# Third stage: three wide PSUM slots in one ring, exponentials of two heads at a time, query packing begun by ScalarE

### What is the reference?

```python
def _L1_xattn_ref(memory, query, seq_mask, b):
    H = NUM_HEADS                     # 8
    depth = UNITS // H                # 256 // 8 = 32
    Q = _split_heads(query, H) * depth ** (-0.5)
    k_mem, v_mem = jnp.split(memory, 2, axis=2)
    K = _split_heads(k_mem, H)
    V = _split_heads(v_mem, H)
    logits = jnp.einsum('bhqd,bhkd->bhqk', Q, K) + b[0]
    mask = seq_mask.astype(jnp.float32)[:, None, None, :]
    logits = logits + -1e+30 * (1.0 - mask)
    weights = jax.nn.softmax(logits, axis=-1)
    out = jnp.einsum('bhqk,bhkd->bhqd', weights, V)
    ...

    x = x + _L0_xattn_ref(_layernorm(x, axis=-1), ctx_2048, ...)
    x = x + _L0_ffn_ref(_layernorm(x, axis=-1), ...)
    x = x + _L1_xattn_ref(ctx_2048, _layernorm(x, axis=-1), mask_BxS2_ik0, L1_xattn_b)
    x = x + _L1_ffn_ref(_layernorm(x, axis=-1), ...)
```

### Which lines change?

- The order list is now called `FILL`. Queries are turned one step ahead of the keys, `S11` and `S15` move one step later, and the second block of maxima is turned in step 7 behind `S15`.
- There are three PSUM slots of 1024 columns, taken in turn by everything: the list's units and the logits, of which two heads fill one slot (`cross`). The two 512-column tensors are gone.
- One exponential covers the two heads of a slot, 128x1024. Waits on the former logit tensors become waits on the slots.
- TensorE multiplies the values of the step before between the two logit pairs, and no longer behind them.
- `pack_queries` is begun by ScalarE, in step 2 behind the second exponential; SyncE begins the rest.
- The ones of `kT` are filled by GpSimd; the second and third fill come behind the first reciprocal root. TensorE waits for them only ahead of the first logits.
- In odd groups the statistics of the next batch move from step 5 to step 1, its normalisation from step 7 to step 6, and GpSimd's root from the group's end to behind its first addition. The second split of the maxima comes behind step 7's units.

```diff
@@ -1312,38 +1312,32 @@
 
 
 
-    UNITS = [
+    FILL = [
         [("S", 1, 0), ("S", 1, 1), ("S", 1, 2)],
-        [("K", 2, 0), ("S", 1, 3), ("S", 1, 4)],
-        [("Q", 2, 0), ("S", 1, 5), ("S", 1, 6)],
+        [("Q", 2, 0), ("S", 1, 3), ("S", 1, 4)],
+        [("K", 2, 0), ("S", 1, 5), ("S", 1, 6)],
         [("S", 1, 7), ("S", 1, 8), ("S", 1, 9)],
-        [("T", -1, 0), ("S", 1, 10), ("S", 1, 11)],
-        [("M", 1, 0), ("S", 1, 12), ("S", 1, 13)],
-        [("S", 1, 14), ("S", 1, 15)],
-        [("M", 1, 1)],
+        [("T", -1, 0), ("S", 1, 10)],
+        [("M", 1, 0), ("S", 1, 11), ("S", 1, 12)],
+        [("S", 1, 13), ("S", 1, 14)],
+        [("S", 1, 15), ("M", 1, 1)],
     ]
     FIRST = -2
     TOTALS = {4: 0, 6: 1, 8: 2, 10: 3}
 
-    def units(G, kt):
-        return [(kind, G + ahead, n) for kind, ahead, n in UNITS[kt] if 0 <= G + ahead < N]
-
+    def fill(G, kt):
+        return [(kind, G + ahead, n) for kind, ahead, n in FILL[kt] if 0 <= G + ahead < N]
+
+    def tile(G, kt):
+        return G * MT + kt
+
+    SLOTS = 3
     place = {}
     for G in range(FIRST, N + 1):
         for kt in range(MT):
-            for unit in units(G, kt):
-                place[unit] = (len(place) % 2, len(place) // 2)
-
-    def tile(G, kt):
-        return G * MT + kt
-
-    def logit_slot(G, kt, e):
-        n = tile(G, kt) * GH + e
-        return n % 2, n // 2
-
-    def exps(G, kt):
-
-        return logit_slot(G, kt, GH - 1)[1] + 1
+            cross = [("X", G, kt * 2 + pair) for pair in range(2)] if 0 <= G < N else []
+            for unit in cross[:1] + fill(G, kt)[:1] + cross[1:] + fill(G, kt)[1:]:
+                place[unit] = (len(place) % SLOTS, len(place) // SLOTS)
 
     def wait(eng, semaphore, value):
 
...
@@ -1386,15 +1380,13 @@
         pvs, sms, o = sb("pvs", [P, S]), sb("sms", [P, S]), sb("o", [P, QT, GD])
         rden = sb("rden", [P, QT, GH])
 
-        slot = [es.enter_context(nc.psum_tensor(f"c_slot{i}", [P, SLOT], F32)) for i in range(2)]
-        st = [es.enter_context(nc.psum_tensor(f"c_st{i}", [P, S], F32)) for i in range(2)]
+        slot = [es.enter_context(nc.psum_tensor(f"c_slot{i}", [P, SLOT], F32)) for i in range(SLOTS)]
         pv = es.enter_context(nc.psum_tensor("c_pv", [P, S], F32))
         sm = es.enter_context(nc.psum_tensor("c_sm", [P, S], F32))
 
         const_done, ones_done, b_loaded, x_loaded, mask_loaded = sem("const_done"), sem("ones_done"), sem("b_loaded"), sem("x_loaded"), sem("mask_loaded")
         k_loaded, v_loaded, r_loaded = ([sem(f"{n}_loaded{g}") for g in range(GROUPS)] for n in "kvr")
-        slot_full, slot_free = [sem(f"slot_full{i}") for i in range(2)], [sem(f"slot_free{i}") for i in range(2)]
-        st_full, st_free = [sem(f"st_full{i}") for i in range(2)], [sem(f"st_free{i}") for i in range(2)]
+        slot_full, slot_free = [sem(f"slot_full{i}") for i in range(SLOTS)], [sem(f"slot_free{i}") for i in range(SLOTS)]
         kh_done, qh_done = sem("kh_done"), sem("qh_done")
         k_packed, q_packed = [sem(f"k_packed{i}") for i in range(3)], [sem(f"q_packed{i}") for i in range(3)]
         chain, stats_done, rstd_done, xn_done = sem("chain"), sem("stats_done"), sem("rstd_done"), sem("xn_done")
@@ -1410,6 +1402,19 @@
         x3_dram = x3.rearrange("b (t p) (g c) -> b g p t c", p=P, g=GROUPS)
         x_dram = x2.rearrange("b (t p) d -> b p t d", p=P)
         mask_dram = mask.rearrange("b (t p) -> b p t", p=P)
+
+        def pack_queries(eng, X):
+            i, n = place["Q", X, 0]
+            eng.wait_ge(qh_done, X + 1)
+            for e in range(GH):
+                own = slice(e * DH, (e + 1) * DH)
+                for part in (0, 2):
+                    eng.dma_start(qT[X % 3][part * DH:(part + 1) * DH, e, :].bitcast(F32), qh[own, :].bitcast(F32)
+                                  ).then_inc(q_packed[X % 3], 16)
+            eng.wait_ge(slot_free[i], n + 1)
+            for e in range(GH):
+                eng.dma_start(qT[X % 3][DH:2 * DH, e, :].bitcast(F32),
+                              ql[e * DH:(e + 1) * DH, :].bitcast(F32)).then_inc(q_packed[X % 3], 16)
 
         block = es.enter_context(nc.Block())
...
                 if G + 4 < N:
                     load_k(G + 4)
-                if G + 2 < N:
-                    pack_queries(G + 2)
                 if G % 2 == 0 and 2 <= (G + 4) // 2 < batches:
                     load_x((G + 4) // 2)
...
 
             def add_pair(G, j):
                 c = tile(G, 2 * j + 1)
-                pool.wait_ge(st_free[1], exps(G, 2 * j + 1))
+                for kt in (2 * j, 2 * j + 1):
+                    for pair in range(2):
+                        i, n = place["X", G, kt * 2 + pair]
+                        pool.wait_ge(slot_free[i], n + 1)
                 wait(pool, sums_done, G * PAIRS + j - 1)
                 nc.gpsimd.tensor_tensor(ps[j % 2][:, :, :], pT[(c - 1) % RING][:, :, :], pT[c % RING][:, :, :], ALU.add
                                         ).then_inc(ps_done, 1)
 
+            pool.wait_ge(const_done, 7)
+            nc.gpsimd.memset(kT[0][SPLIT:DEEP, :, :].bitcast(F32), 1.0).then_inc(ones_done, 1)
+            pool.wait_ge(ones_done, 1)
             root(0)
+            pool.wait_ge(rstd_done, 1)
+            for i in (1, 2):
+                nc.gpsimd.memset(kT[i][SPLIT:DEEP, :, :].bitcast(F32), 1.0).then_inc(ones_done, 1)
+            pool.wait_ge(ones_done, 3)
             root(1)
             for G in range(N):
                 for j in range(PAIRS):
                     add_pair(G, j)
-                if G % 2 and (G + 3) // 2 < batches:
-                    root((G + 3) // 2)
+                    if j == 0 and G % 2 and (G + 3) // 2 < batches:
+                        root((G + 3) // 2)
 
 
         @block.tensor
...
                 else:
                     turn_back(X)
 
-            def logits(G, kt, e):
-
-                i, n = logit_slot(G, kt, e)
-                if kt == 0 and e % 2 == 0:
-                    pe.wait_ge(m_rows, G * 2 + e // 2 + 1)
-                elif kt == 0:
-                    j, turned = place["M", G, e // 2]
-                    pe.wait_ge(slot_free[j], turned + 1)
-                wait(pe, st_free[i], n)
-                nc.tensor.matmul(st[i][:, :], kT[G % 3][0:DEEP, e, kt * P:(kt + 1) * P], qT[G % 3][0:DEEP, e, :],
-                                 start=True, stop=True).then_inc(st_full[i], 1)
+            def cross(G, kt, pair):
+
+                if kt == 0 and G < 3:
+                    pe.wait_ge(ones_done, G + 1)
+                if kt == 0:
+                    i, turned = place["M", G, pair]
+                    pe.wait_ge(slot_free[i], turned + 1)
+                out, full = acquire(("X", G, kt * 2 + pair))
+                for h in range(2):
+                    e = 2 * pair + h
+                    mm = nc.tensor.matmul(out[:, h * S:(h + 1) * S], kT[G % 3][0:DEEP, e, kt * P:(kt + 1) * P],
+                                          qT[G % 3][0:DEEP, e, :], start=True, stop=True)
+                mm.then_inc(full, 1)
 
             def weighted_values(G, kt):
 
-                pe.wait_ge(st_free[1], exps(G, kt))
+                for pair in range(2):
+                    i, n = place["X", G, kt * 2 + pair]
+                    pe.wait_ge(slot_free[i], n + 1)
                 if kt == 0:
                     pe.wait_ge(v_loaded[G % 2], (G // 2) * 16 + 16)
...
                 mm.then_inc(sums_done, 1)
 
             pe.wait_ge(const_done, 7)
-            pe.wait_ge(ones_done, 3)
             for G in range(FIRST, N + 1):
                 for kt in range(MT):
-                    todo = units(G, kt)
+                    todo = fill(G, kt)
                     if 0 <= G < N:
-                        logits(G, kt, 0)
-                        logits(G, kt, 1)
+                        cross(G, kt, 0)
                     if todo:
                         shared(todo[0])
-                    if 0 <= G < N:
-                        logits(G, kt, 2)
-                        logits(G, kt, 3)
                     if kt and 0 <= G < N:
                         weighted_values(G, kt - 1)
                     if not kt and 0 <= G - 1:
                         weighted_values(G - 1, MT - 1)
+                    if 0 <= G < N:
+                        cross(G, kt, 1)
+                    for unit in todo[1:2]:
+                        shared(unit)
                     if totals_at(G, kt):
                         totals(*totals_at(G, kt))
-                    for unit in todo[1:]:
+                    for unit in todo[2:]:
                         shared(unit)
 
 
...
+            def exponent(G, kt, pair):
+
                 c = tile(G, kt)
-                if e == 0:
+                if pair == 0:
                     if kt == 0:
                         act.wait_ge(penalty_done, (G // 2) * 2 + 2)
                     wait(act, pv_step, c - RING + 1)
                     if c >= RING:
```

(57 more changed lines are left out.)

### What does the profiler show before the change?

How to read it: one execution, slowest core, us unless ns; L and a number is a source line. 1 busy time by engine, 2 the same in 40 slices (tenths; PEclk the granted TensorE clock), 3 DMA queues, 4 the chain that set the end, 5 groups by cost and what they waited for, 6 DMA issues and landing times. The chain is left out here.

```text
span 4064.2 us, 62946 instructions
## 1 busy us (share of the span) xinstructions
PE 3540.2 (87%) x21874; PEld 2588.1 (64%) x21874; DVE 2587.9 (64%) x4959; ACT 1833.5 (45%) x2986; POOL 1243.5 (31%) x875
## 2 busy tenths in 40 slices
PE   7999999999999999999999999994554888888688
PEld 6777777777777777777777777773332434434377
DVE  5765766666566566657657676664796666666444
ACT  3444444444444344534434453442442555555422
POOL 3322322332232233233224223221010444444422
PEclk9999999999999999999999999997896999999899
DMA  2001001001001101100010010001114434432110
GB/s 76 23 29 29 18 29 35 23 19 37 25 14 38 35 14 33 34 15 23 29 35 18 29 34 23 14 15 62 37 52 112 111 103 107 112 92 72 43 42 32
DMA packets 200165, 174.81 MB, mean 43 GB/s; under 512 B 21600, under 2 KB 177632, under 8 KB 199904
## 3 DMA queue, kind: packets, MB, share of 16 engines
q1 hardware_dynamic: 199904, 171.43, 14.7%
HBM read 116.86 MB, written 16.78 MB: 33 GB/s over the span
## 5 line engine op out<-in xcount | busy, mean ns | idle before, releaser
L716 DVE CUSTOM_DVE_ANT_0 a_scored<-a_slot,a_zero 128x1024 f32<-128x1024 f32 x512 | 626.5, 1224 | 664.8 <-PE a_slot L486 645.2
L637 ACT ACTIVATE a_probs<-a_scored,a_bias 128x1024 f32<-128x1024 f32 x512 | 591.2, 1155 | 487.7 <-DVE a_bias L720 487.1
L497 PE MATMUL a_tb<-a_ident,a_probs 128*128 128x128 f32 x4096 | 559.2, 279 | 89.5 <-DVE a_pt L726 76.6
L497 PEld LDWEIGHTS a_tb<-a_ident,a_probs 128*128 128x128 f32 x4096 | 488.4, 144 | 183.3 <-DVE a_pt L726 89.3
L513 PE MATMUL a_pv<-a_pt,a_v 128*64 128x256 f32 x4096 | 528.5, 396 | 2.7 <-issue 2.7
L340 POOL TENSOR_SCALAR a_kst<-a_k_raw 128x1024 fp32r<-128x1024 f32 x128 | 132.3, 1051 | 1236.6 <-ACT a_k_raw L619 1236.6
L1694 ACT ACTIVATE c_pT<-c_st,c_pen_key 128x512 f32<-128x512 f32 x512 | 324.2, 685 | 228.3 <-PE c_st L1607 226.5
L1791 DVE CUSTOM_DVE_ANT_0 c_plain<-c_slot,c_penalty 128x1024 f32<-128x1024 f32 x256 | 303.2, 1221 | 164.1 <-PE c_slot L1563 164.0
L1519 POOL TENSOR_TENSOR c_ps<-c_pT 128x2048 f32<-128x2048 f32 x64 | 292.7, 4574 | 369.4 <-ACT c_pT L1694 369.4
L643 ACT COPY a_pt<-a_tb 128x512 f32<-128x512 f32 x512 | 298.4, 583 | 219.3 <-PE a_tb L497 217.7
L513 PEld LDWEIGHTS a_pv<-a_pt,a_v 128*64 128x64 f32 x4096 | 273.5, 139 | 161.5 <-issue 65.2
(11 more groups left out here) (233 smaller groups left out, 6829.1 us busy)
## 6 DMA issues: line engine op xcount, KB each, us to landing
a_ctx_in<-in_ctx SPq DMA_DIRECT2D x32, 512.0 KB, 4.5
a_wk_raw<-in_L_xattn_Wkv SPq DMA_DIRECT2D x64, 256.0 KB, 2.7
a_wv_raw<-in_L_xattn_Wkv SPq DMA_DIRECT2D x32, 512.0 KB, 4.0
c_kT<-c_kh SPq DMA_DIRECT2D x128, 128.0 KB, 2.4
a_wq_raw<-in_L_xattn_Wq SPq DMA_DIRECT2D x64, 128.0 KB, 2.4
c_k_in<-in_ctx SPq DMA_DIRECT2D x16, 512.0 KB, 4.8
c_kT<-c_kl SPq DMA_DIRECT2D x64, 128.0 KB, 2.4
c_qT<-c_qh SPq DMA_DIRECT2D x128, 64.0 KB, 2.5
```

The source lines that it names most:

```text
L497: mm = nc.tensor.transpose(tb[k][:, j * P:(j + 1) * P], p[s % 2][:, m:m + P], ident[:, :])
L637: nc.scalar.activation(p[s % 2][:, :], scored[s % 2][:, :], ACT.Exp, bias=bias[:, s:s + 1], scale=SCALE, accum_out=dsum[:, s:s + 1]).then_ ...
L716: nc.vector.tensor_tensor_reduce(scored[s % 2][:, :], src[:, :], zero[:, 0:1].to_broadcast([P, M]), 1.0, LEAST, ALU.add, ALU.max, rowmax[: ...
```

### How long did it take before?

| what | value |
|---|---|
| time, median of 3 runs | 4070.95 us (4047.3 to 4073.53) |
| time of the profiled execution | 4066.21 us |
| its span in the profile | 4064.2 us |
| busy in 3200 to 3300 us of it: TensorE | 85.86 us |
| busy there: VectorE | 65.51 us |
| busy there: ScalarE | 59.00 us |
| busy there: GpSimd | 42.13 us |
| granted TensorE clock there | 0.93 |
| data moved there | 111 GB/s |

### What was expected?

The matrix engine was taken to bound the third stage; a group of 36.5 + 1.5 + 4.2 = 42.2 us saved 0.6, 10 over sixteen, the head 15, together about 25 to 30; predicted 4040 us, range 3985 to 4078.

### What happened to the run time?

Slower: a run takes 0.9% more time than it did.

The changed kernel takes 4101.34 us (median of 8 runs, 4090.37 to 4110.26), and the kernel before 4069.38 (8 runs). The ratio is 1.009, 95% interval 1.0066 to 1.0114: slower by 0.9%, where 0.7% faster was forecast.

A forecast was written before the change was run, and what follows sets the result against it.

The forecast's parts named there:

- TensorE bounds the middle of the stage: Middle of the third stage: the matrix engine bounds the kernel, busy 85.86 of 100 us.
- its work takes no longer: Third stage, each group of heads: some 36.5 of 42.8 us are matrix work, and that does not change.
- a third slot and the later second split take 4.8 us of gaps out of a group: Third stage, each group: gaps, mostly waits for maxima on VectorE, fall from 6.3 us to 1.5.
- ScalarE's pause costs 4.2 us a group: Twelve transfers hold ScalarE 7.6 us; TensorE has some 5 us of other units; 4.2 us lost in each of 14 groups.
- the head gains 15 us: Start of the third stage: kT fills on GpSimd and packings on two queues gain 15 us.
- its own 25 to 30 us: Whole kernel: total gain forecast from the groups, 10 us over sixteen, and the head, 15 us.
- The way to slower that was named: Logits and scores share one order; pause exposed 7 us, group 45 us, kernel about 4095; slower by over 1% had 0.13.
- a wide exponential is off the path: ScalarE: two exponentials take 1.27 us, one wide may take 1.15; no gain, as ScalarE idles 146 of 400 us.

### Why was the prediction wrong?

**What happened.** The kernel became slower by 0.9% because ScalarE, which gives the exponentials, issued twelve transfers in one go in every group and stood still for them: 118.6 us in 14 pauses. TensorE waited 79.7 us for exponentials, nearly all of it in 14 waits behind these pauses, and in the 6.8 us behind each its granted clock was 0.50 to 0.71, partly at the 1.2 GHz level (0.5). With the same transfers begun by SyncE and all else of the change kept, the kernel took 4015.5 us instead of 4101.3 (0.9885 of the kernel before instead of 1.009), and with the twelve split over four steps, still on ScalarE, 4020.0. With the old layout and only these issues on ScalarE it took 4162.3 against 4061.0 of the kernel before beside it.

**That TensorE bounds the middle of the stage: right; that its work takes no longer: wrong in the changed kernel.** The windows of 3200 to 3600 us, in this order before, after, and with the query transfers begun by SyncE (the rest of the change kept):

```profile
core 0: us, PE busy (x) PEld busy (x) DVE busy (x) ACT busy (x) POOL busy (x), PEclk, DMA share, GB/s
3200.00:3600.00 400.00, 337.20 (x1751) 160.94 (x1750) 254.71 (x468) 231.24 (x372) 174.19 (x42) 0.92 0.41 105
3200.00:3600.00 400.00, 329.68 (x1667) 152.18 (x1668) 261.57 (x435) 200.61 (x216) 168.12 (x40) 0.90 0.37 96
3200.00:3600.00 400.00, 358.00 (x1918) 159.31 (x1918) 316.11 (x507) 229.00 (x244) 191.67 (x47) 0.98 0.45 116
```

A group takes 42.34, 45.47 and 39.41 us in these three. The busy share times this length gives, as an estimate, 35.7, 37.5 and 35.3 us of work a group, and 6.6, 8.0 and 4.1 us of gaps. The same work (about 189 matmul records a group in both) took 2.2 us longer with the pauses, at a granted clock of 0.90, than without them, at 0.98.

**That a third slot and the later second split take 4.8 us of gaps out of a group: right in kind, but in its size this step failed too.** The change without ScalarE's issues, read from the run with SyncE packing, took 2.9 us out of a group (42.34 to 39.41); of 6.6 us of gaps 4.1 stayed, not 1.5. This is the largest miss of the sum. TensorE's main waits that remain in that run, over 3110 to 3815 us (in total, times, longest):

```profile
PE c_slot L1565 <- DVE c_top L1801: 16.2, 7, 2.3
PE c_slot L1610 <- DVE c_o L1824: 13.5, 14, 1.0
PE c_slot L1610 <- ACT c_pT L1699: 12.4, 38, 0.4
PE c_slot L1574 <- DVE c_ml L1815: 11.3, 17, 4.0
```

They are for the row maxima, the results, exponentials and the splits of the maxima. Which part of the change gave the 2.9 us (the third slot, the wide exponential, the new order) was not tried apart. The first wait is new: GpSimd's addition and a small VectorE instruction now meet in every second group. The profile of the changed kernel shows it in its timeline:

```profile
3358.85 4.69 POOL L1512 TENSOR_TENSOR c_ps<-c_pT 128x2048 f32<-128x2048 f32 x1 [3.76 <-ACT c_pT L1697]
3359.05 4.53 DVE L1774 TENSOR_SCALAR c_pen_key<-c_pen_key,c_b_col 128x8 f32<-128x8 f32 x1
...
3365.03 1.22 PE L1563 MATMUL c_slot<-c_kT,c_qT 96*128 96x512 f32 x2 [2.31 <-DVE c_top L1801]
```

An instruction on 128x8 elements that took 0.22 us now takes 4.53 us, and ends at 3363.58 with GpSimd's addition (3363.54); the next scores wait 2.31 us. It happens seven times, and these seven are the 16.2 us of waits for the row maxima. The split of the first maxima meets GpSimd's addition in nearly every group; it did so before the change too, and took 1.64 us then and 3.07 in the run with SyncE packing, for 0.17 alone. What these meetings cost in the end was not tried by itself. The Trainium skill, "SBUF — State Buffer", section "SBUF: two separate sides", says that VectorE and GpSimd share a port pair under an exclusive lock: where a VectorE instruction uses this pair, in a 2-port mode for one, the instruction that starts first has it until its end, and the other blocks. The trace agrees in its times (the VectorE instruction started 0.20 us behind GpSimd's and ended 0.04 us behind it); which mode it ran in no run here shows.

**That ScalarE's pause costs 4.2 us a group: this step failed.** The mechanism was named: twelve issues hold ScalarE, and TensorE then waits for a slot. Its price was 6.06 us a group (45.47 less 39.41), in 14 groups 85 us where 59 were counted. By the estimates above the pause added 3.9 us of gaps to a group (4.1 to 8.0), close to the 4.2, and 2.2 us of work at the lower clock (35.3 to 37.5), which the forecast had at nothing. Around one pause the granted clock was 1.00 ahead, 0.51 for 6.8 us behind, and 1.00 after that. With the old order of the kernel before and ScalarE's twelve issues the same two terms came to 5.3 and 1.6 us a group. That the gaps came out near 4.2 was partly luck, as its parts were off. An issue took 0.78 us on ScalarE beside SyncE's packing, not the 0.64 read from SyncE alone, so ScalarE was idle 8.5 us a time and not 7.6. TensorE's other work covered some 3.5 us of the pause looked at (3327.4 to 3330.9), not 5, and it waited some 5.6 us a time. Against that, a pause covers waits that come up without it: with SyncE packing TensorE waited 13.5 us for the results and 12.4 for exponentials ahead of the logits, and in the changed kernel 0.9 and 7.6. With the twelve issues two steps later ScalarE was idle 6.9 us a time, and a group took 45.97 us, no less: the price is not the pause's length alone. On issue time the Trainium skill, "DMA: Bandwidth & Descriptors", section "Issuing engines are not separate DMA queues", says that a second issuing engine saves only the sequencer time of starting the transfers, "usually small relative to the DMA itself". For one transfer the trace agrees: an issue took 0.78 us, and the transfer landed 3.5 to 3.8 us after its issue (medians of 3200 to 3600 us). Twelve in a row were not small beside the work of the engine that issued: 8.5 us against exponentials of 1.1.

**That the head gains 15 us: it gained 8.1.** The stage's start to its first exponential fell from 69.8 to 61.7 us, and to its first scores from 36.3 to 31.9. The parallel packing is worth 5.8 of it (67.5 us to the first exponential with both packings on SyncE, and 37.7 to the first scores). The fills moved to GpSimd did not come off the path as counted: the normalisation of x ran beside them and took 7.92 us, for 1.38 before.

**The sum.** 16 groups times 2.9 saved is 47, the head 8, 14 pauses times 6.06 lost are 85: 30 us slower, against 29.5 measured for the stage. The forecast's terms, counted in the same way, had 77 and 15 saved and 59 lost (its own 25 to 30 us set the pause against all 16 groups, where it has only 14). So the layout was off by 30 us, the pause by 26 and the head by 7. Neither of the two larger misses makes the kernel slower by itself: with the pause put right alone the sum is still 7 us faster, with the layout put right alone 3. The way to slower that was named had 36.5 of work, 1.5 of gaps and a pause exposed for 7 us, 45 us a group and 4095 in all. The measured 45.47 and 4101 are near it, partly by luck: the runs show 35.3 of work, 4.1 of gaps and 6.06 for the pause. Its reason, that logits and scores share one order, is no condition either, as the old layout lost 6.8 us a group to the same issues.

**That a wide exponential is off the path: right as far as the waits show.** One takes 1114 ns for two heads, two took 1.27 us together, and ScalarE mostly waited for TensorE either way (146.0 us idle in 400 before; 204.2 after, 76.0 of it the pauses). It was not tried by itself.

### What carries over to other kernels?

Transfers issued by a computing engine are instructions in its order: count issues times 0.6 to 0.8 us as a hole in what it produces, and compare the unbroken hole with the work its consumer has in hand. Twelve at once cost 6 us a group here, four times three cost nothing that could be measured. Price a stop of TensorE above the idle time it adds: here 2.2 us of work at the lower clock came on top of 3.9 us of gaps. A wide slot more does not clear the gaps by itself; ask of each wait what remains of it. And look ahead for small VectorE instructions that a moved GpSimd instruction will now meet.

### What did the runs show of the hardware that was not expected?

- Behind a stop of 6.36 us TensorE ran at a granted clock of 0.51 for 6.8 us; behind the 14 stops of 4.7 to 6.5 us the clock of the next 6.8 us was 0.50 to 0.71. Behind seven stops of 2.3 us, in windows of 6.5 us, it was 1.00 three times, 0.74 three times and 0.53 once. Without the long stops the clock in 3200 to 3300 us was 0.98, against 0.93 in the kernel before and 0.88 with them.
- Two engines that issue at once slow each other: eight issues took 5.1 us on SyncE alone, and 6.24 on ScalarE with 5.85 on SyncE side by side. With ScalarE's issues two steps later, mostly behind SyncE's, the pauses fell from 8.5 to 6.9 us each. Now and then issues are as slow on SyncE alone: four took 3.17 us in one case.
- A VectorE instruction of 0.22 us on 128x8 elements took 4.53 us when it started 0.2 us behind a GpSimd addition, and beside two fills by GpSimd four VectorE instructions took 7.92 us, for 1.38.
